# Row loads of a routed expert network issued by ScalarE, and three of its weight copies merged into one

### What does this kernel compute?

```python
xf = x.reshape(-1, h)                                  # 2048 x 192
gate_scores = xf @ gate_w + gate_b                     # 6 experts
topk_scores, topk_idx = jax.lax.top_k(gate_scores, 2)
topk_weights = jax.nn.softmax(topk_scores, axis=1)
hmid = jax.nn.gelu(jnp.einsum('nh,ehf->nef', xf, w1) + b1, approximate=False)   # f = 768
expert_out = jnp.einsum('nef,efh->neh', hmid, w2) + b2
sel = jnp.take_along_axis(expert_out, topk_idx[:, :, None], axis=1)
out = jnp.einsum('nk,nkh->nh', topk_weights, sel)
```

### What does the change do?

ScalarE issues the row loads of double blocks 3 to 14, each behind the Gelu and rounding of the block two before, and reads their place from `off_i` ahead of that work; blocks 0 to 2 stay with SyncE. The three edge copies of a block become one with a semaphore of its own, issued after the third piece and waited for by TensorE ahead of the first.

```diff
@@ SyncE, load_weights
                     sp.dma_start(fix[:, q, 0:3, :].rearrange("p s c -> p (s c)").bitcast(f32),
                                  w1[:, bass.ds(e, 1), q, 0:3, :].rearrange("p a s c -> p (a s c)").bitcast(f32)).then_inc(s_fix[q], 16)
-                    sp.dma_start(fix[0:REST + 2, q, 3, :].bitcast(f32),
-                                 w1e[:, bass.ds(e, 1), q, :].rearrange("p a c -> p (a c)").bitcast(f32)).then_inc(s_fix[q], 16)
+                sp.dma_start(fix[0:REST + 2, :, 3, :].bitcast(f32),
+                             w1e[:, bass.ds(e, 1), :, :].rearrange("p a q c -> p (a q) c").bitcast(f32)).then_inc(s_edge, 16)
@@ SyncE, the loop
             load_pair(1)
             load_weights(1)
             load_pair(2)
-            with sp.Fori(2, PAIR - 1) as p:
+            with sp.Fori(2, PAIR) as p:
                 load_weights(p)
-                load_pair(p + 1)
-            load_weights(PAIR - 1)
@@ ScalarE
+            def load_pair(p, at):
+                act.wait_ge(v_ring, SING + 2 * p)
+                for n in range(2):
+                    act.dma_start(rowin[n][:, :], routed[bass.ds(at + n * P, P), :]).then_inc(s_rowin[n], 16)
+
+            def wide_turn(p, par):
+                at = act.value_load(off_i[0:1, bass.ds(p + 2 + SING, 1)], min_val=0, max_val=PADROW)
+                wide_hidden(p, par)
+                load_pair(p + 2, at)
+                wide_low(p - 1)
+
             hi(SING - 1)
             wide_hidden(0, 0)
             ylow_(SING - 1, (SING - 1) % 2)
-            wide_hidden(1, 1)
-            wide_low(0)
-            with act.Fori(1, PAIR // 2) as i:
+            wide_turn(1, 1)
+            with act.Fori(1, PAIR // 2 - 1) as i:
                 for d in range(2):
-                    wide_hidden(2 * i + d, d)
-                    wide_low(2 * i + d - 1)
+                    wide_turn(2 * i + d, d)
+            wide_turn(PAIR - 3, 0)
+            wide_hidden(PAIR - 2, 1)
+            wide_low(PAIR - 3)
             wide_hidden(PAIR - 1, 0)
@@ TensorE, wide_up
                 for q in range(PIECE):
-                    pe.wait_ge(s_fix[q], 32 * p + 32)
+                    pe.wait_ge(s_fix[q], 16 * p + 16)
+                    if q == 0:
+                        pe.wait_ge(s_edge, 16 * p + 16)
```

More of the change, by code:

```diff
@@ L301, in program @@
         s_made = [sem("s_made0"), sem("s_made1")]
-        s_fix = [sem(f"s_fix{n}") for n in range(PIECE)]
+        s_fix, s_edge = [sem(f"s_fix{n}") for n in range(PIECE)], sem("s_edge")
         p_wup, a_wgelu, a_whi, v_wlo, p_wdn = (sem(n) for n in ("p_wup", "a_wgelu", "a_whi", "v_wlo", "p_wdn"))
```

### Where does the old version spend its time?

The page is one execution under the profiler, slowest core; times in us unless marked ns, Lnnn a source line. Parts: engine busy times, 40 slices in busy tenths (PEclk is TensorE's granted clock), DMA queues, the critical chain, the costliest instruction groups (busy, mean ns, idle before and its releaser), DMA issues. The chain is left out here.

```text
span 356.3 us, 10130 instructions
## 1 busy us (share of the span) xinstructions
PE 306.6 (86%) x3085; PEld 276.8 (78%) x3086; DVE 222.9 (63%) x791; ACT 174.4 (49%) x398; POOL 162.5 (46%) x204
## 2 busy tenths in 40 slices
PE   5999999999999997554999989899888898987535
PEld 4788988888888886423899889799888888887424
DVE  7865688778878787673466666446555555554045
ACT  1354767766667765320344564444444444444025
POOL 1773647757676666550023324334333333445500
PEclk9999999999999999867699999989999999999658
DMA  5866123322233203113211355556565656660178
GB/s 127 203 174 168 57 62 109 95 79 78 78 87 102 78 23 125 34 56 119 84 31 35 102 196 191 203 189 211 207 213 204 211 204 218 219 214 15 43 261 270
DMA packets 35718, 47.87 MB, mean 134 GB/s; under 512 B 5456, under 2 KB 27247, under 8 KB 35691
## 3 DMA queue, kind: packets, MB, share of 16 engines
q1 hardware_dynamic: 31947, 41.04, 35.9%
q0 software_dynamic: 3312, 6.33, 5.2%
q10 hardware_dynamic: 432, 0.15, 0.2%
HBM read 18.05 MB, written 9.18 MB: 76 GB/s over the span
## 5 line engine op out<-in xcount | busy, mean ns | idle before, releaser
L1239 PE MATMUL bank<-w2s,hTh 128*128 x222 | 69.3, 377 | 2.7 <-DVE row L1176 2.4
L593 POOL DMA_INDIRECT made<-row,dest x37 | 41.6, 1124 | 36.7 <-DVE row L1176 32.0
L589 POOL TENSOR_TENSOR ylow<-ylow,b2all 128x192 f32<-128x192 f32 x37 | 21.6, 597 | 79.1 <-ACT ylow L769 57.1
L1239 PE MATMUL bank<-w2s,hTl 128*128 x222 | 57.0, 257 | 0.0
L1239 PE MATMUL up_ps<-xh,fix 128*128 128x256 f32 x180 | 47.7, 286 | 1.2 <-DVE xm L1153 1.2
L1239 PEld LDWEIGHTS bank<-w2s,hTh 128*128 128x128 f32 x222 | 43.5, 196 | 3.3 <-issue 3.2
L1239 PEld LDWEIGHTS bank<-w2s,hTl 128*128 128x128 f32 x222 | 44.3, 199 | 0.0
L1161 DVE TENSOR_TENSOR hTl<-arena,hTh 128x512 fp32r<-128x512 f32 x45 | 30.9, 688 | 12.2 <-ACT hTh L763 11.6
L548 POOL DMA_INDIRECT routed<-row,slot x32 | 32.9, 1029 | 9.1 <-issue 9.1
L769 ACT ACTIVATE ylow<-bank 128x192 f32<-128x192 f32 x30 | 8.4, 328 | 56.9 <-PE bank L1239 56.9
L1239 PEld LDWEIGHTS up_ps<-xh,fix 128*128 128x128 f32 x180 | 34.3, 191 | 1.5 <-DVE xm L1153 1.5
(11 more groups left out here) (220 smaller groups left out, 809.3 us busy)
## 6 DMA issues: line engine op xcount, KB each, us to landing
fix<-w1all SPq DMA_DIRECT2D x45, 384.0 KB
row<-routed SPq DMA_DIRECT2D x37, 97.0 KB, 1.9
raw<-in_w SPq DMA_DIRECT2D x12, 288.0 KB, 4.7
w2s<-made SPq DMA_DIRECT2D x8, 384.0 KB, 6.2
fix<-w1all SPq DMA_DIRECT2D x45, 66.0 KB
raw<-in_w SPq DMA_DIRECT2D x12, 192.0 KB, 3.5
raw<-in_w SPq DMA_DIRECT2D x6, 384.0 KB, 3.0
xin<-in_x SPq DMA_DIRECT2D x8, 96.0 KB, 2.4
```

Source lines behind the costliest of these rows:

```text
L589: pool.tensor_tensor(ylow[par][:, :], ylow[par][:, :], b2all[:, bass.ds(e * C, C)], ALU.add).then_inc(g_b2, 1)
L593: pool.indirect_dma_start(out=made[:, :], out_offset=bass.IndirectOffsetOnAxis(ap=dest[par][:, :], axis=0), in_=yrow[par][:, 0:C], in_offs ...
L1239: return pe.matmul(o, a, b_, start=start, stop=stop)
```

### How long did it take before?

| | |
|---|---|
| time, median of 3 runs | 358.06 us (357.12 to 364.25) |
| profiled execution | 358.09 us, span 356.3 us |
| TensorE busy | 306.6 us (86%) |
| VectorE, ScalarE, GpSimd busy | 222.9, 174.4, 162.5 us |
| double blocks' weight copies | 45 of 384 KB, 45 of 66 KB, issued by SyncE |
| row loads | 37 of 97 KB, issued by SyncE, median 1.9 us from issue to landing |

### Did it help?

The kernel now needs 3.5% more time.

The changed kernel takes 370.17 us (368.4 to 371.95), the kernel before 360.96 us beside it; the ratio is 1.035, with a 95% interval of 1.026 to 1.045. The change makes the kernel slower by 3.5%. The ratio compares fast runs alone, and two of the four runs of the kernel before, 363.86 and 364.25 us, were over 1.5% above its fastest, which leaves 357.59 us to divide by. The profiled execution took 369.34 us, span 367.5 us, against 358.09 and 356.3 us.

A forecast was written before the change was run, and what follows sets the result against it. The prediction took SyncE's issuing, 8.63 us per double block against TensorE's 7.5 us, to bound the loop. Removing 9.8 us of row waits and giving back 1 us made about 9 us less: 349 us, between 345.5 and 354.5 us.

The forecast's parts named there:

- SyncE's issues set the pace of the loop: Double-block loop: SyncE alone issues six weight copies and two row loads, never resting, 8.63 us per block against TensorE's 7.5 us.
- the row wait of 9.8 us: TensorE in the double blocks: 11 waits for rows, 0.9 us each, should go nearly whole once ScalarE issues the rows.
- the 9 us forecast: Whole kernel: 9.8 us of row waits saved less 1 us given back, about 9 us less.
- 1 us had been given back: ScalarE's register load and issues delay its Gelu and VectorE's row split: 0.1 us in 12 blocks.
- A turn of 7.5 us: TensorE's need per double block: 3.97 us for up-projection and transposes, about 3.5 us for the down-projection.
- just fit: Between up-projections, some 4 us: issues of 0.53 and 0.8 to 1.2 us plus a landing of about 2 us fit.
- a landing of about 2 us: Merged edge copy, after its issue and before the next up-projection: time to land, given as an estimate.
- only 0.05 for slower: Whole kernel: chance given to slower, beside 0.65 for faster by over 2% and 0.30 for within 2%.
- The strongest way to the other side: Merged edge copy takes three times 0.80 us to issue, lands late; 1.8 us waits in twelve blocks, about 369 us; no own chance.
- The rival: Experiments' theory: ScalarE's row loads delay weight copies in the transfer engines; rows alone still 360 us or more; no chance given.

### Why was the prediction wrong?

The main cause of the slower time is the merged edge copy: it can be issued only when the last of three pieces is free, and it is needed by the first. TensorE then waits 17.8 us in 14 turns for weights, and two more spells of slow clock come with the waits. With the row loads moved and the copies left separate the kernel took 346.05 us; with the merge on top 370.17 us: the merge costs 24 us there. The profiled executions of these two differ by 369.34 - 346.40 = 22.9 us. Over the 13 turns behind the first wait 15.6 us of this are waits for weights, 3 x 1.5 us the slow spells, and about 0.2 us in each turn come on top, 2.6 us: a turn with a wait took 7.68 us besides the wait, one without a wait 7.47 us.

- That SyncE's issues set the pace of the loop, and the row wait of 9.8 us would go if ScalarE issued the rows, was right. Between 240 and 320 us of the kernel before the trace shows no wait of SyncE at all. Moving the row loads alone took the kernel from 359.51 to 346.05 us, 13.5 us, more than the 9 us forecast: besides the 9.8 us went the one slow spell of the kernel before (about 1.5 us) and some 0.2 us in each of the eleven turns that had held a row wait. For ScalarE's register load and issues 1 us had been given back; no wait of TensorE in the loop shows such a delay. A turn of 7.5 us was forecast for a TensorE that never waits; 7.47 us were measured.
- The step that failed is that the merged edge copy would "just fit" between two up-projections: an issue of 0.53 us for the third piece, one of 0.8 to 1.2 us for the merged copy and a landing of about 2 us in some 4 us. The issues were right (0.49 and 0.98 us). The landing was mis-sized: it was borrowed from a 97 KB row load, whose median was 1.9 us from the start of its issue. The merged copy landed 4.0 us after the start of its issue and so 3.0 us after its end (median of 13 turns, 3.5 to 4.7 us from the start; with the merge alone also 4.0 us). Two small terms had been put at nothing: 0.4 us from the start of the last product that reads `fix` to the issue of the third piece, and 0.2 us from the landing to the first matmul. Together it is 1.0 us to the start of the merged copy's issue, 4.0 us to its landing and 0.2 us to the matmul, 5.2 us, where transposes and down-projection fill about 4.1 (242.82 to 246.93 us): over one microsecond short, on average 1.27 us in 14 turns. A sum that comes out at nearly its bound, with one term taken from another transfer, should not have been given only 0.05 for slower.
- Why it takes so long to land is shown in parts. In the changed kernel its first packet moves 1.8 us after the start of its issue, its last is through 1.6 us later, and its landing follows 0.6 us after that (medians of 13 turns). The large copies ahead of it are the smaller part: where it was issued ahead of the third piece its first packet still moved 1.7 us after that start (median), and in no turn of the loop, with the merged copy in any place, sooner than 1.57 us. Its own packets are slow: with the merge alone, the stretch in which only the edge copy is left shows a busy share of 0.66 to 0.67 at 172 to 184 GB/s, where the microsecond before, with large copies in flight, moved 375 to 412 GB/s. The semaphore events of the trace show 11 landings for each edge copy and 16 for a large one, and 11/16 is 0.69. The Trainium skill (DMA: Bandwidth & Descriptors, section Why a DMA increments its semaphore by 16 and not by 1) says that a copy issued from SyncE or ScalarE runs on the largest number of engines up to 16 that divides the slowest dimension of both its access patterns; for 66 partitions this is 11, for 128 it is 16. The trace agrees with both counts; no run here merged the edges over another number of partitions.
- The strongest way to the other side had been named with its time, 369 us, by a late merged copy. Its reason was a slow issue of three times 0.80 us; the issue took 0.98 us, and it was the landing that was late. That 369 comes so near to 370.17 us is in part luck: it was worked out from waits of 1.8 us in twelve blocks, and there were 14 of 1.27 us and two more slow spells.
- The rival, that row loads from ScalarE disturb the weight copies, is at most a minor part. With the rows moved and the copies separate TensorE had no wait for weights; with the merge alone and the rows back on SyncE the merged copy landed as late, TensorE waited 16.0 us for weights and the kernel took 365.64 us, 6.1 us over the kernel before; with the row loads moved as well 17.8 us and 370.17 us. The 4.5 us between these two are about 1.8 us of wait and two more slow spells (three against one) at about 1.5 us; whether the row loads bring the spells on was not tried.
- That this copy costs through its deadline, and not through the number, size or meeting of the copies as such, two runs show: the same merged copy issued ahead of the third piece took 357.1 us, and with two buffers for the edges, needed a turn later, 350.96 us. There it took 3.9 us to land, and TensorE did not wait for weights at all.

### What carries over to other kernels?

Before copies are merged, write down for each part when its buffer comes free and when it is first read: the merged copy has the latest of the first and the earliest of the second, and what lies between must hold issue, queue and landing of this very copy, not of another. The Trainium skill (DMA: Bandwidth & Descriptors, section Rules for kernel authors) advises to coalesce many small transfers into one large one. Here the measurement went the other way: three copies of 66 KB were quicker apart, 346.05 against 370.17 us, since each had its own deadline; with a second buffer for the merged copy most of that price was gone (350.96 us). An engine that only issues transfers can set the pace of a loop without appearing as busy, as SyncE did with a turn of 8.63 us where TensorE needed 7.47: compare its turn with the compute engine's, and move issues to an engine with idle time.

### What did the runs show of the hardware?

Waits of TensorE of 1.66, 1.82 and 2.22 us were followed in three turns of the changed kernel by a granted clock near 0.5 (1.2 in place of 2.4 GHz) for some 3 us, at a price of about 1.5 us each; a wait of 1.69 us in the same kernel was not, nor one of 2.15 us with the merge alone. That the waits bring the spells on is therefore likely but not shown. Issuing a copy over 66 partitions took SyncE 0.80 to 0.88 us for 66 KB and 0.98 us for 198 KB, one over 128 partitions 0.49 to 0.55 us for 384 KB. The copy of 198 KB over 66 partitions landed 4.0 us after the start of its issue (median) with 11 landing events, the one of 384 KB over 128 partitions 2.9 us after it with 16.
